# Log decays of a chunk as one f16 product of running sums in two halves, laid by VectorE for eight chunks

**Trace summary.** The page is one execution under the profiler, slowest core; times in us unless marked ns, Lnnn a source line. Parts: engine busy times, 40 slices in busy tenths (PEclk is TensorE's granted clock), DMA queues, the critical chain, the costliest instruction groups (busy, mean ns, idle before and its releaser), DMA issues.

```text
span 1354.7 us, 43954 instructions; the slowest of 8 cores (1342.4 to 1354.7 us)
## 1 busy us (share of the span) xinstructions
PE 1217.7 (90%) x19080; PEld 867.2 (64%) x19080; DVE 791.6 (58%) x1360; ACT 655.9 (48%) x1526; POOL 409.6 (30%) x661
## 2 busy tenths in 40 slices
PE   4799999978989969889999999999799898788897
PEld 4677873445556845557897788534565586455587
DVE  3422247957764368985573123598487525799654
ACT  3344314456664447664434442245476545567451
POOL 5000000006655216665200000000176540477640
PEclk9799999988999979899979999999699999799999
DMA  6000000001000010004010000000100000100001
GB/s 111 1 1 1 1 1 1 0 1 27 4 4 2 3 25 4 4 15 60 3 48 1 1 1 1 0 1 0 26 4 4 3 3 2 26 4 4 3 3 47
DMA packets 33309, 15.24 MB, mean 11 GB/s; under 512 B 32288, under 2 KB 32864, under 8 KB 32992
## 3 DMA queue, kind: packets, MB, share of 16 engines
q1 hardware_dynamic: 31920, 12.14, 4.6%
q10 hardware_dynamic: 1200, 0.30, 0.1%
HBM read 6.10 MB, written 3.15 MB: 7 GB/s over the span
## 4 chain that ended last, share of the span: by engine, by line
PE 76%; DVE 12%; issue 5%; ACT 3%; SPq 2%; DVEq 1%; DMA 0%; ACTq 0%; POOL 0%; PEldq 0%
PE bank L977 9%; PE bank L709 7%; PE bank L697 7%; PE bank L920 6%; PE bank L885 6%; PE bank L864 5%; PE bank L906 5%; PE bank L960 5%; PE bank L757 4%; DVE arena L1477 4%; PE bank L786 3%; PE bank L999 2%; PE bank L719 2%; PE bank L545 2%; PE bank L727 2%
## 5 line engine op out<-in xcount | busy, mean ns | idle before, releaser
L1303 POOL TENSOR_TENSOR arena<-arena 128x96 f32<-128x96 f32 x256 | 125.5, 509 | 379.5 <-DVEq L349 379.5
L388 POOL TENSOR_TENSOR arena<-arena 128x384 f32<-128x384 f32 x128 | 147.0, 1149 | 115.8 <-ACT arena L1206 103.5
L1590 DVE TENSOR_TENSOR r<-a,tri 128x768 f16<-128x768 f16 x256 | 162.9, 638 | 2.8 <-PE bank L885 2.7
L1303 POOL TENSOR_TENSOR arena<-ecum,arena 128x96 f32<-128x96 f32 x256 | 118.7, 495 | 107.4 <-PE bank L960 91.8
L885 PE MATMUL bank<-r,after 128*128 128x384 f16 x512 | 134.2, 346 | 13.1 <-DVE arena L388 12.3
L1122 ACT ACTIVATE arena<-arena 96x256 f32<-96x256 f32 x256 | 136.9, 536 | 14.7 <-DVEq L349 14.7
L1074 ACT ACTIVATE arena<-bank,bias 128x384 f32<-128x384 f32 x144 | 83.7, 581 | 108.9 <-PE bank L697 105.6
L1639 DVE TENSOR_TENSOR arena<-arena,bank 96x512 f32<-96x512 f32 x64 | 63.9, 998 | 121.7 <-PE bank L977 121.5
L1456 DVE COPY arena<-bank 96x384 f32<-96x384 f32 x48 | 39.3, 818 | 158.5 <-PE bank L709 158.5
L1477 DVE SCALAR_TENSOR_TENSOR arena<-arena,wconv 96x1024 f32<-96x1024 f32 x88 | 112.2, 1280 | 24.7 <-ACT arena L1100 22.2
L977 PE MATMUL bank<-arena 32*32 32x128 f32 x3072 | 125.3, 271 | 0.0
(11 more groups left out here) (166 smaller groups left out, 1944.5 us busy)
## 6 DMA issues: line engine op xcount, KB each, us to landing
arena<-dec SPq DMA_DIRECT2D x4, 780.0 KB, 7.1
arena<-in_x SPq DMA_DIRECT2D x2, 1536.0 KB, 12.2
out<-arena SPq DMA_DIRECT2D x8, 384.0 KB, 3.0
arena<-in_x SPq DMA_DIRECT2D x2, 768.0 KB, 16.5
cst<-in_consts SPq DMA_DIRECT2D x1, 483.0 KB, 4.8
wbc<-in_wbc SPq DMA_DIRECT2D x1, 192.0 KB, 3.2
arena<-in_W2T ACTq DMA_DIRECT2D x1, 144.0 KB, 4.8
arena<-in_W ACTq DMA_DIRECT2D x1, 144.0 KB, 6.6
```

What stands on the lines that cost most here:

```text
L388: return eng.tensor_tensor(mk[:, c % WRING].rearrange("p (r t) -> p r t", r=R), decays, gm3[:, c, :].unsqueeze(1).broadcast_to((128, R, Q) ...
L1303: return tt(own_rows(c), rc(weight)[:, c, :].rearrange("p (g r) -> p g r", g=HALF).unsqueeze(3).broadcast_to((128, HALF, RH, N)), tok3[:, ...
L1590: v.tensor_tensor(r16[:, c % 2].rearrange("p k (t r) -> p k t r", r=R), a16[:, :, R * c:R * c + R].unsqueeze(2).broadcast_to((128, 2, Q, R ...
```

**Old kernel.**

| | before |
|---|---|
| time, median of 3 runs | 1357.97 us (1352.52 to 1368.01) |
| profiled execution, time | 1356.52 us |
| span of its slowest core | 1354.7 us (cores 1342.4 to 1354.7) |
| TensorE matmul busy | 1217.7 us (90%) |
| VectorE busy | 791.6 us (58%) |
| ScalarE busy | 655.9 us (48%) |
| GpSimd busy | 409.6 us (30%) |
| chain that ended last | TensorE 76%, VectorE 12%, issue 5%, ScalarE 3% |

**Task.**

```python
# x: (16, 64, 64, 96); R=6 heads of DH=32, N=16 states, K=4 directions
xi = silu(conv3x3(x @ w_in) + b_conv)              # 192 channels
xs = stack([rows, columns, reversed rows, reversed columns])
x_dbl = einsum("blkd,kcd->blkc", xs, x_proj_weight) # dt (6), B (16), C (16)
dt = softplus(dts + dtb)                            # one per token and head
decay = exp(dt * As)
h = decay * h + (dt * u) * B_t                      # over 4096 tokens
y = sum_n(h * C_t) + u * D
# the four directions are merged, layer norm, @ w_out, + x
```

**Patch.** In place of laying each chunk's a against the triangle, the running sum of a inside each chunk is made once per order, for all chunks: VectorE clips a at -88 and repeats it four times (`clip_a`), TensorE makes the running sums in the transposed form (two small f32 products per chunk, in eight pieces of eight chunks), ScalarE copies them to f16 (the high half) and VectorE subtracts to get the low half (`minus_parts`). A log decay is then the difference of two running sums, which one f16 product of 128 rows gives: rows hold the high and low halves for each head and direction, and 64 further rows hold a step pattern that puts a large negative number where the decay must be nothing. VectorE lays both operands of that product for a piece of eight chunks with eight tensor_scalar operations, for two pieces in the preparation and for the other six inside the loop, two operations after a chunk (`next_parts`). The second f16 product and `spread_a` go. TensorE also writes the low 64 rows of each of four banks with a copy of constants ahead of the sums, and the sums stand behind all `cb` instead of ahead of the last two. VectorE makes every second copy of u in order 0 and every fourth in order 1, which ScalarE made before (`copy_u`). The exponentials are laid by head rather than by token.

```diff
+UCOPY = (2, 4)
+PIECE = 8
+NPIECE = NC // PIECE
+KS = 4
+VR = KS * R
...
+FLOOR = -88.0
+NEVER = 30000.0
...
-        dtraw, expn, onep, den, aclip = (take(NC * R, ring_at + k * NC * R) for k in range(5))
+        dtraw, expn, onep, den = (take(NC * R, ring_at + k * NC * R) for k in range(4))
+        aclip = take(NC * VR, ring_at)
+        h16 = take(PIECE * Q).bitcast(F16).rearrange("p (s n) -> p s n", s=2)
+        rhs16 = bct_flat[:, 0:PIECE * R * Q].bitcast(F16).rearrange("p (s i r t) -> p s i r t", s=2, i=PIECE, r=R)
+        lhs16 = bct_flat[:, PIECE * R * Q:].bitcast(F16).rearrange("p (s i d t) -> p s i d t", s=2, i=PIECE, d=2)
...
+        def u_on_dve(o, c):
+            return c % UCOPY[o] == 1
...
+            def steps():
+                for d in range(2):
+                    mm(bank[0][64 + 32 * d:96 + 32 * d, 256:256 + Q], K["ident"][0:Q, 0:Q:2], K["tri"][0:Q, :],
+                           start=True, stop=True, skip_group_check=True)
...
                     def sums():
 
+                        pe.wait_ge(tok_out, img * (2 * NC // TB) + (o + 1) * (NC // TB))
+                        apart(pe)
+                        for k in range(CUMBANK):
+                            mm(bank[k][0:64, :], K["ident"][64:128, 0:64], cst[64:128, 0:512], start=True, stop=True, skip_group_check=True)
                         pe.wait_ge(aa_ready, img * 2 + (o + 1))
-                        mm(bank[7][:, 0:NC * R], K["after"], aa[:, :], start=True, stop=True).then_inc(cum_ready, 1)
-                        mm(bank[6][:, 0:NC * R], K["upto"], aa[:, :], start=True, stop=True)
-                        for h in range(R):
-                            for d in range(2):
-                                part = slice(Q * d, Q * d + Q)
-                                i = mm(bank[2 + d][0:C, 0:NC], headrow[part, h, :], rc(aa)[part, :, h], start=(h == 0), stop=(h == R - 1))
-                        i.then_inc(cum_ready, 1)
+                        apart(pe)
+                        mm(bank[7][:, 0:NC * R], K["after"], aa[:, :], start=True, stop=True, skip_group_check=True).then_inc(cum_ready, 1)
+                        for k in range(NPIECE):
+                            pe.wait_ge(clip_ready, (img * 2 + o) * NPIECE + (k + 1))
+                            if k >= CUMBANK:
+                                pe.wait_ge(v_ready, (img * 2 + o) * NPIECE + (k - CUMBANK + 1))
+                            apart(pe)
+                            for i in range(PIECE):
+                                c = PIECE * k + i
+                                for d in range(2):
+                                    j = mm(bank[k % CUMBANK][32 * d:32 * d + VR, i * Q:(i + 1) * Q], aclip[Q * d:Q * d + Q, c * VR:(c + 1) * VR],
+                                           K["tri"][Q * d:Q * d + Q, :], start=True, stop=True, skip_group_check=True)
+                            j.then_inc(cumt_ready, 1)
+                            if k == CUMBANK - 1:
+                                mm(bank[6][:, 0:NC * R], K["upto"], aa[:, :], start=True, stop=True, skip_group_check=True)
+                                pe.wait_ge(wsuf_ready, img * 2 + (o + 1))
+                                apart(pe)
+                                for h in range(R):
+                                    for d in range(2):
+                                        part = slice(Q * d, Q * d + Q)
+                                        j = mm(bank[7 - d][0:C, NC * R:NC * R + NC], headrow[part, h, :], rc(aa)[part, :, h],
+                                               start=(h == 0), stop=(h == R - 1), skip_group_check=True)
+                                j.then_inc(cum_ready, 1)
...
                         for b in range(EARLY, NC // CB):
-                            if b == SUMS:
-                                sums()
                             cb(o, b)
+                        sums()
...
                     def log_decay(c):
 
-                        pe.wait_ge(r_ready, n0 + (c + 1))
+                        k, i = divmod(c, PIECE)
+                        pe.wait_ge(parts_ready, (img * 2 + o) * NPIECE + (k + 1))
                         if c >= 2:
                             if on_pool(o, c - 2):
                                 pe.wait_ge(e_ready, n0 + (c - 1))
                             else:
                                 weighed(pe, img, o, c - 2)
 
-                        for k, part in enumerate((r16[:, c % 2, 0, :], r16[:, c % 2, 1, :])):
-                            i = mm(bank[2 + c % 2][:, 0:R * Q], after16[:, :], part, start=(k == 0), stop=(k == 1))
-                        i.then_inc(d_ready, 1)
+                        mm(bank[2 + c % 2][:, 0:R * Q], lhs16[:, k % 2, i].rearrange("p d s -> p (d s)"),
+                           rhs16[:, k % 2, i].rearrange("p r t -> p (r t)"), start=True, stop=True).then_inc(d_ready, 1)
...
                         ac(wsuf[:, :], bank[7][:, 0:NC * R], ACT.Exp).then_inc(wsuf_ready, 1)
+                        for k in range(CUMBANK):
+                            cums_in_half(k)
                         act.wait_ge(cum_ready, (img * 2 + o) * 2 + 2)
-                        ac(dec[0:C, 1:SLOT], bank[2][0:C, 0:NC], ACT.Exp)
-                        ac(dec[0:C, SLOT:SLOT + NC], bank[3][0:C, 0:NC], ACT.Exp)
+                        ac(dec[0:C, 1:SLOT], bank[7][0:C, NC * R:NC * R + NC], ACT.Exp)
+                        ac(dec[0:C, SLOT:SLOT + NC], bank[6][0:C, NC * R:NC * R + NC], ACT.Exp)
                         ac(ecum[:, :], bank[6][:, 0:NC * R], ACT.Exp).then_inc(cum_exp, 1)
+                        for k in range(CUMBANK, NPIECE):
+                            cums_in_half(k)
+                    def cums_in_half(k):
+                        act.wait_ge(cumt_ready, (img * 2 + o) * NPIECE + (k + 1))
+                        if k >= 2:
+                            act.wait_ge(v_ready, (img * 2 + o) * NPIECE + (k - 1))
+                        ac(h16[0:64, k % 2], bank[k % CUMBANK][0:64, :], ACT.Copy).then_inc(h_ready, 1)
...
-                            ac(ee[:, c % WRING, :].rearrange("p (r t) -> p r t", r=R), d.rearrange("p (t r) -> p r t", r=R), ACT.Exp).then_inc(e_ready, 1)
+                            ac(ee[:, c // 2 % 2, :], d, ACT.Exp).then_inc(e_ready, 1)
...
+            def row_masks():
+                X = mybir.AxisListType.X
+                v.tensor_copy(v16[64:128, :].rearrange("p (c t) -> p c t", c=NC), steps16[64:128, :].unsqueeze(1).broadcast_to((64, NC, Q)))
...
+                v.scalar_tensor_tensor(rmul[:, :], kind[:, 0, :], -1.0, kind[:, 1, :], ALU.mult, ALU.subtract)
+                v.tensor_tensor(radd[:, :], kind[:, 2, :], kind[:, 3, :], ALU.add)
+                own(v.tensor_scalar(never[:, :], mask_d[:, :], NEVER, None, ALU.mult))
+                v.tensor_scalar(rmul[:, :], rmul[:, :], never[:, 0:1], never[:, 1:2], ALU.add, ALU.subtract)
+                v.tensor_scalar(radd[:, :], radd[:, :], never[:, 0:1], None, ALU.subtract)
+                v.tensor_scalar(lmul[:, :], own_d[:, :], split[:, 2:3], None, ALU.mult)
+                own(v.tensor_scalar(ladd[:, :], own_d[:, :], split[:, 1:2], None, ALU.mult))
+                v.tensor_tensor(lmul[:, 0:1], lmul[:, 0:1], mask_d[:, 0:1], ALU.add)
+                v.tensor_tensor(lmul[:, 1:2], lmul[:, 1:2], mask_d[:, 1:2], ALU.subtract)
+                v.tensor_tensor(ladd[:, 1:2], ladd[:, 1:2], mask_d[:, 1:2], ALU.add)
...
-                    def a_in_halves():
-                        dve.wait_ge(aa_ready, img * 2 + (o + 1))
-                        own(v.tensor_scalar(aclip[:, :], aa[:, :], -1000.0, None, ALU.max))
-                        own(v.tensor_copy(a16[:, 0, :], aclip[:, :]))
-                        own(v.tensor_tensor(a16[:, 1, :], aclip[:, :], a16[:, 0, :], ALU.subtract))
+                    def clip_a(k):
+                        part = slice(PIECE * k, PIECE * (k + 1))
+                        v.tensor_scalar(aclip.rearrange("p (c k r) -> p c k r", c=NC, k=KS)[:, part],
+                                        rc(aa)[:, part].unsqueeze(2).broadcast_to((128, PIECE, KS, R)),
+                                        FLOOR, None, ALU.max).then_inc(clip_ready, 1)
+                    def minus_parts(k):
+                        dve.wait_ge(h_ready, (img * 2 + o) * NPIECE + (k + 1))
+                        v.scalar_tensor_tensor(v16[0:64, k * PIECE * Q:(k + 1) * PIECE * Q], h16[0:64, k % 2], split[0:64, 0:1],
+                                               bank[k % CUMBANK][0:64, :], ALU.mult, ALU.subtract).then_inc(v_ready, 1)
+                    def lay_parts(k, j):
+                        src = v16[:, k * PIECE * Q:(k + 1) * PIECE * Q].rearrange("p (i t) -> p i t", i=PIECE)
+                        if j < R:
+                            return v.tensor_scalar(rhs16[:, k % 2, :, j, :], src, rmul[:, j:j + 1], radd[:, j:j + 1], ALU.mult, ALU.add)
+                        d = j - R
```

(120 more changed lines are left out.)

**After the run.** New time over old: 1.0365, so slower.

The changed kernel takes 1409.52 us (median of 4 runs, 1407.8 to 1473.98) against 1358.29 us for the kernel before. The ratio is 1.0365, 95% interval 1.029 to 1.0441: about 51 us slower. The forecast was 1347 us, with a range to 1376 us. The highest run of the changed kernel, the highest run of two experiments and most runs of a third (the kernel before without its second product) had the cores of one die at a lower clock than the others; ratios leave such runs out, and that third experiment is read on cores 2 to 7, which its profiled run left undisturbed.

A forecast was written before the change was run, and what follows sets the result against it. The prediction took TensorE to bound the main loops, with VectorE just as full in order 1. Loops giving back 46 us and preparations costing 36 us made -10 us: 1347 us, range 1314 to 1376 us.

The forecast's parts named there:

- The removed product: Main loops: dropping one of each chunk's two f16 products gives back about 0.16 us a chunk, 10.5 us an order.
- the 46 us: Main loops: total gain expected over all four, from 12 us each in order 0 and 11 us in order 1.
- The closing of gaps by VectorE's relief: Main loops: VectorE loses 0.61 us a chunk, gains about 0.21 for laying and 0.1 to 0.2 for copies, closing some gaps.
- The filling of the rows: Preparation: filling the rows of constants costs TensorE some 3.4 us, most of it while a is not ready.
- The running sums and what follows: Preparation, unhidden: eight pieces of sums cost 8.3 us; last copy, last subtraction and a laid piece about 3.5 us.
- the 3.5 us at the end: End of the preparation: the last copy, the last subtraction and a laid piece take about 3.5 us.
- 9 us later: Preparation: each order's loop starts some 9 us later than before, 36 us over four orders.
- The way to a slower kernel that the prediction named: Laying at half speed between exponential and weighing: loops gain 7 us each, preparation loses 12, 1378 us; slower by over 1%: 0.22.

**Why the prediction was wrong.**

The prediction held that the loops would shorten by 46 us and the preparations lengthen by 36 us, for 1347 us. The kernel took 1409.5 us against 1358.3 us. The main cause is the work that the change puts between the moment a (dt·A) is ready and the main loop of each order, and that nothing hides: that stretch went from 41.8 to 101.5 us over the four orders, 59.7 us more, where the mean span of the cores grew by 50.0 us. With the products that clear the banks left out alone, it fell by 27.7 us and the kernel took 1378.5 us. The second cause is that the loops gave back 7.1 us in place of 46.

- The removed product. The step "one gives back about 0.16 us, 10.5 us an order" failed, with the 46 us built on it: the loops gave back 7.1 us, 9.7 in order 0 and less than nothing (-2.6) in order 1. Two things ate it. First, in the stretches of the traces at full clock the time from the start of a log decay's weight load to that of the next group fell from 499 to 337 ns (medians) where the weighed product follows, but only from 499 to 455 ns where the state products follow, as they do at every second chunk: 0.10 us a chunk and not 0.16. Second, with less to do, TensorE was granted the full clock less often: time at half clock in the loops rose from 36 to 89 us. At the 0.23 us lost per us at half clock that the kernel with TensorE kept busy before the loops showed, the two together leave 26 less 12, or 14 us (an estimate); why only 7.1 came is open. Made twice in the changed kernel, the product cost only 7.8 us in the loops and brought that time down to 30 us. The second product left out alone, in the kernel before, shortened the loops of order 0 by 9.6 us and lengthened those of order 1 by 9.9 us (cores 2 to 7).
- The closing of gaps by VectorE's relief. The prediction put the new laying at 0.28 us an operation; in the loop of order 0 it took 0.485 us (0.555 for the two of eight that lay the stationary operand), which for 48 operations over 64 chunks is 0.38 us a chunk in place of 0.21, against 0.61 us of the old laying. And VectorE was not what the loop of order 0 waited for: ahead of scaling u it idled 19.5 us of 90 before, 18.5 of them for TensorE's transposes, and 23.4 of 84 after. In order 1, where it had been full, its relief may have been worth something: the loops took 198.2 us in the changed kernel against 205.6 us with only the product gone, on the same cores 2 to 7. But the first had 54 us at half clock and the second 75, and no run changes VectorE's work alone.
- The filling of the rows. The prediction had "some 3.4 us, most of it while a is not ready". It took 7.1 us, at half clock (at full clock eight records of the same width took 3.7 us, ahead of the loop in the kernel where TensorE was kept busy there, so the price was nearly right and the clock wrong), and started 0.4 us after a was ready, since the last C·B product ahead of it in TensorE's order had itself waited for a mask. With these products left out 27.7 us came back over four orders; the forecast had at most 13.6 for them (four times 3.4), and less as it took most of them to be hidden.
- The running sums and what follows. The 8.3 us for the sums held (8.8 us), and so nearly did the 3.5 us at the end (3.9 us from the start of the last copy, at 322.08 us, to the end of the laying). "9 us later" in all became 15, a difference that the clearing's 7.1 us cover. The terms listed for these 9 us don't add up to them, so how much of the clearing they hold can't be told. With seven eighths of the sums left out only 2.5 us an order came back, so they are not the term to cut alone.
- The clock at the start of the loops was in no term of the sum. TensorE idles 4.2 us (order 0) and 6.6 us (order 1) while VectorE makes the last subtraction and lays the second piece, in order 1 also its skip sums (2.5 us), and the loop then starts at half clock. The Trainium skill, TensorE: Matmul & The Clock Gate, Part 1: The HAM clock gate, says that the throttled clock is the default and that activity releases it. The traces agree here: with the idle time filled with products, every loop started at full clock, half-clock time in the loops fell from 88.8 to 41.5 us and the loops took 11.1 us less.
- The way to a slower kernel that the prediction named, slow laying between exponential and weighing, came near the laying's price (0.56 us an operation) and named the wrong place. TensorE's wait for VectorE's weighing ahead of a log decay stayed small: 0.5 us of 90 before and 0.9 of 84 after in order 0, 6.2 us of 97 before and 4.6 of 95 after in order 1. The preparation cost 15 us an order, not 12, and the loops gave back 1.8 us each on average, not 7.

What stays open: why the log decay's time comes back in full ahead of one group of products and hardly ahead of the other; why the loops gave back 7.1 us and not the estimated 14; and the effect by themselves of VectorE's share of the copies of u, of its laying and of the exponentials' new order, which weren't tried alone. With the clearing gone and the idle time filled the kernel took 1368.7 us, still 1.2% slower than the kernel before: 32 us more in the preparations against 17 us less in the loops.

**What to carry to other kernels.**

Work moved out of a loop into a stage that every engine must end before the loop starts can be paid in full, and the stage's own chain must be laid out in time like the loop's; here 60 us of it bought 7. Before counting on a removed matmul, look at what follows it and at what TensorE's clock does when it has less to do. A bank need not be cleared where a later zero factor covers its unused rows (their contents must be finite); to clear it once, outside the chain, is another way, which wasn't tried here.

**What the hardware showed that was not expected.**

- TensorE was busy without a pause for the 7 us of the clearing products (64 rows, 64 columns, all weights zero) and the granted clock stayed at 0.50, on all cores and in all four orders, inside stretches of 13.7 to 17.1 us at half clock. With these products left out the preparations held 25 us at half clock in place of 51. The Trainium skill, TensorE: Matmul & The Clock Gate, Part 1: The HAM clock gate, says that sustained matmul activity releases the clock; in this stretch it did not, and the measurement decides.
- Taking 0.16 us of TensorE's work out of a chunk of 1.5 us brought repeated falls to the half clock in the middle of loops, in which TensorE was still busy 88.9 of 102 us: time at half clock in the two loops of order 1 rose from 18 to 58 us. The rise came both at the start of these loops (14 to 25 us) and further on (4 to 33 us). With the work put back 21 us were left, 10 of them past the start.
- A time at half clock cost about 0.23 us per us in these loops (0.12 in order 0, 0.35 in order 1), not half of it; that each chunk also waits for the other engines is the likely reason, not a shown one.
- GpSimd's 128x96 multiplications in the loop of order 0, whose code didn't change, took 0.38 us where they took 0.46 us before. With only the product gone, and VectorE laying each chunk's a as before, they took 0.47 us. The laying operations of VectorE took 0.34 us each while GpSimd stood idle and 0.485 us in the loop beside it. This suggests that the two engines slow each other; no run takes that apart.
